# Expert tiles two ahead of their down projection, with filler matmuls, earlier loads and moved side work, in a four-layer gated cross-attention network

**Profile.** The page is one execution under the profiler, slowest core; times in us unless marked ns, Lnnn a source line. Parts: engine busy times, 40 slices in busy tenths (PEclk is TensorE's granted clock), DMA queues, the critical chain, the costliest instruction groups (busy, mean ns, idle before and its releaser), DMA issues.

```text
span 903.8 us, 13407 instructions
## 1 busy us (share of the span) xinstructions
PE 786.9 (87%) x4668; PEld 594.8 (66%) x4668; DVE 541.4 (60%) x1188; ACT 305.0 (34%) x528; POOL 247.1 (27%) x148
## 2 busy tenths in 40 slices
PE   5899797899989999769999997799997689738997
PEld 3667586444568866558888885688885233326886
DVE  5576885677576563335565566655555578566554
ACT  1234222555523202234343433333331266513331
POOL 2505332300144317032222221344440100014441
PEclk9999999899979999969999999899998799957999
DMA  9601157000232100161111001222211000002210
GB/s 326 175 1 52 40 84 103 1 2 3 92 88 70 41 1 18 35 244 36 59 47 46 12 0 37 70 87 87 87 36 70 1 2 2 2 23 70 87 52 24
DMA packets 23133, 52.26 MB, mean 58 GB/s; under 512 B 3251, under 2 KB 7731, under 8 KB 23091
## 3 DMA queue, kind: packets, MB, share of 16 engines
q1 hardware_dynamic: 23091, 51.71, 20.5%
HBM read 49.01 MB, written 2.49 MB: 57 GB/s over the span
## 4 chain that ended last, share of the span: by engine, by line
PE 71%; DVE 16%; issue 5%; ACT 3%; DMA 2%; POOL 2%; SPq 1%; DVEq 0%; ACTq 0%; POOLq 0%
PE ps L959 19%; PE ps L968 10%; PE ps L1921 3%; PE ps L1884 3%; PE ps L1910 2%; PE ps L1302 2%; PE ps L1314 2%; PE ps L1837 2%; PE ps L1365 2%; PE ps L1839 2%; PE ps L1838 2%; PE ps L1622 2%; PE ps L1345 2%; PE ps L1627 1%; PE ps L946 1%
## 5 line engine op out<-in xcount | busy, mean ns | idle before, releaser
L1963 POOL TENSOR_TENSOR l2a_w_rest<-l2a_w,l2a_w_top 128x1536 fp32r<-128x1536 f32 (+1 forms) x16 | 37.9, 2378 | 117.4 <-ACT l2a_w_top L1989 112.4
L1057 POOL TENSOR_TENSOR l2f_w_rest<-slots,l2f_w_top 128x768 fp32r<-128x768 f32 x25 | 52.5, 2102 | 63.6 <-ACT l2f_w_top L1003 51.6
L1450 DVE TENSOR_REDUCE l3x_top<-ps 128x1 f32<-128x512 f32 x64 | 43.3, 689 | 15.5 <-PE ps L1314 15.3
L1450 DVE TENSOR_REDUCE l1x_top<-ps 128x1 f32<-128x384 f32 x64 | 39.1, 622 | 16.7 <-PE ps L1318 16.5
L1057 POOL TENSOR_TENSOR l0f_w_rest<-slots,l0f_w_top 128x768 fp32r<-128x768 f32 x16 | 31.7, 1994 | 49.7 <-ACT l0f_w_top L1003 49.7
L403 PE MATMUL ps<-ident,h 128*128 128x128 f32 x80 | 15.8, 356 | 33.1 <-DVE h L366 30.3
L959 PE MATMUL ps<-h_top,l2f_w_top 128*128 128x512 f32 x100 | 44.2, 442 | 0.0
L1057 POOL TENSOR_TENSOR l3f_w_rest<-slots,l3f_w_top 128x768 fp32r<-128x768 f32 x16 | 33.0, 2068 | 37.2 <-ACT l3f_w_top L1003 35.7
L1107 DVE TENSOR_TENSOR l2f_acted<-l2f_acted,ps 128x512 f32<-128x512 f32 x25 | 17.2, 687 | 43.1 <-PE ps L959 43.1
L2073 DVE COPY l_kT<-ps 128x384 f32<-128x384 f32 x32 | 16.3, 552 | 42.3 <-PE ps L1896 42.3
L959 PE MATMUL ps<-h_rest,l2f_w_top 128*128 128x512 f32 x100 | 40.0, 400 | 0.0
(11 more groups left out here) (486 smaller groups left out, 2413.4 us busy)
## 6 DMA issues: line engine op xcount, KB each, us to landing
slots<-in_moe_w SPq DMA_DIRECT2D x55, 384.0 KB, 3.1
l2a_w<-in_l2a_w SPq DMA_DIRECT2D x8, 768.0 KB, 4.4
k_stack<-in_fp_w SPq DMA_DIRECT2D x8, 384.0 KB, 11.9
k_stack<-l0x_k_bounce SPq DMA_DIRECT2D x12, 256.0 KB
l2a_w<-in_l2a_w SPq DMA_DIRECT2D x8, 256.0 KB, 3.0
z<-in_fp_s SPq DMA_DIRECT2D x4, 384.0 KB
k_stack<-in_fp_s SPq DMA_DIRECT2D x4, 384.0 KB
l0x_k_bounce<-l0x_k_parts SPq DMA_DIRECT2D x3, 512.0 KB, 4.8
```

The source lines that it names most:

```text
L1057: nc.gpsimd.tensor_tensor(w_rest[:, slot, :], slots[:, slot, :], w_top[:, slot, :], ALU.subtract)\
L1450: V.tensor_reduce(top[:, 2 * b + half, h:h + 1], ps[:, bank, 0:width], AX.X, ALU.max)\
L1963: nc.gpsimd.tensor_tensor(w_rest[:, slot, lo:hi], w[:, slot, lo:hi], w_top[:, slot, lo:hi], ALU.subtract).then_inc(cut.sem, 2)
```

**Timings so far.**

| what | value |
|---|---|
| median of 3 runs | 901.05 us (901.03 to 903.02) |
| the profiled execution's own time | 905.89 us |
| its span | 903.8 us |
| mean granted TensorE clock | 0.945 |
| TensorE matmul busy | 786.9 us (87%) |
| VectorE / ScalarE / GpSimd busy | 541.4 / 305.0 / 247.1 us |
| chain that ended last, by engine | PE 71%, DVE 16%, issue 5%, ACT 3% |

**Reference program.**

```python
x = x + tanh(g_xattn[0]) * L0_xattn(layernorm(x), ctx, ...)   # one head of 256
x = x + tanh(g_ffn[0])   * L0_ffn(layernorm(x), ...)          # 4-bit weights, gelu, 2048 hidden units
x = x + tanh(g_xattn[1]) * L1_xattn(layernorm(x), ctx)        # 16 causal heads
x = x + tanh(g_ffn[1])   * L1_ffn(layernorm(x), ...)          # 8 experts of 176, two picked, and a shared one
x = x + tanh(g_xattn[2]) * L2_xattn(layernorm(x), ctx, ...)   # linear attention
x = x + tanh(g_ffn[2])   * L2_ffn(layernorm(x), ...)          # self-attention, then 16 experts, six picked
x = x + tanh(g_xattn[3]) * L3_xattn(layernorm(x), ctx, ...)   # binarized weights, quantized activations
x = x + tanh(g_ffn[3])   * L3_ffn(layernorm(x), ...)          # 8 experts of 256, two picked
# a feed-forward part: inter = act(gate(x)) * up(x), times the router's weight; out = down(inter)
```

**Patch.** In `ffn_stage` TensorE's order becomes gate_up(j + 2), then down(j). There are four activation buffers in place of two; l0f has three PSUM bank pairs, the other parts two, whose up half is free after the first of VectorE's four operations. In l0f ScalarE makes the hidden tile's top in place of VectorE. A further `decode` and the first `dequantize` move into l0's attention, one step each into the gaps of the l0f norm, and the last `decode` is spread over four tiles. The third layer's values move from the l0f norm to the norm of l1's attention, and the last quarter of its keys behind the l0f transposes. The self-attention's weights load when its predecessor's mixing is done, and not when `x` is. Matmuls of zeros (`keep_busy`) stand at the kernel's start, around the norm in l3's output, and ahead of the l3f norm.

```diff
@@ -154,10 +154,19 @@
                          start=False, stop=True, skip_group_check=True)
 
 
+def keep_busy(nc, c, bank, times):
+
+
+    for _ in range(times):
+        nc.tensor.matmul(c.ps[:, bank, :], c.zero_bf[:, 0:P], c.zero_bf[:], start=True, stop=True,
+                         skip_group_check=True)
...
+def decode_step(nc, dve, c, i, step):
+
+
+    V, own, first, second, w = nc.vector, c.own, c.spread, c.z_words, c.codes[i]
+    if step == 0:
+        dve.wait_ge(c.packed_loaded[i].sem, c.packed_loaded[i].at(16))
+        settle(dve, own, V.tensor_scalar(first, w, 0xF0, 12, ALU.bitwise_and, ALU.logical_shift_left))
+    elif step == 1:
+        settle(dve, own, V.scalar_tensor_tensor(out=second, in0=w, scalar=0xF, in1=first, op0=ALU.bitwise_and,
+                                                op1=ALU.bitwise_or))
+    elif step == 2:
+        settle(dve, own, V.scalar_tensor_tensor(out=first, in0=second, scalar=3, in1=second, op0=ALU.logical_shift_left,
+                                                op1=ALU.bitwise_or))
+    else:
+        V.tensor_scalar(w, first, 9, 0x8E008E00 - (1 << 32), ALU.logical_shift_left, ALU.bitwise_and)\
+            .then_inc(c.coded.sem, 1)
+        dve.wait_ge(c.coded.sem, c.coded.at(i + 1))
+
+
+def decode(nc, dve, c, i, first=0, end=4):
+
+    for step in range(first, end):
+        decode_step(nc, dve, c, i, step)
+
+
+def dequantize(nc, dve, c, i, h, rest_ready=None):
+
+
+    V, own = nc.vector, c.own
+    if h == 0:
+        dve.wait_ge(c.scales_loaded[i % 2].sem, c.scales_loaded[i % 2].at(16 * (i // 2 + 1)))
+        if i >= 2:
+            dve.wait_ge(rest_ready.sem, rest_ready.at(2 * i - 2))
+    half = c.codes[i].bitcast(F16).rearrange("p (n h) -> p h n", h=2)
+    pair, sc = c.slots[:, 2 * (i % 2):2 * (i % 2) + 2, :], c.scales[i % 2]
+    own.up(V.tensor_tensor(
+        pair[:, :, 256 * h:256 * h + 256], half[:, h, 0:512].rearrange("p (s n) -> p s n", s=2),
+        sc[:, 0:512].rearrange("p (s n) -> p s n", s=2), ALU.mult))
+    V.tensor_tensor(pair[:, h, 512:768], half[:, h, 512:768], sc[:, 512:768], ALU.mult)\
...
@@ -356,6 +389,8 @@
         if self.rms:
             copy_sums(1)
             c.x_ready(dve)
+        if beside_root is not None:
+            beside_root()
         dve.wait_ge(self.rstd_ready.sem, self.rstd_ready.at(1))
         at = self.roots - TT
         for t in range(TT):
@@ -369,6 +404,8 @@
             for t in range(TT):
                 V.tensor_scalar(self.first_out[:, t, :], src[:, t, :], self.moments[:, t, 0:1], self.rstd[:, t:t + 1],
                                 ALU.subtract, ALU.mult).then_inc(self.first_done.sem, 1)
+        if beside_turn is not None:
+            beside_turn()
         dve.wait_ge(self.turned.sem, self.turned.at(1))
         if self.direct:
             self.evacuate(V, 1, self.c.h_top).then_inc(self.dve_out.sem, 1)
...
+            pe.wait_ge(c.zeroed.sem, c.zeroed.at(9))
+            keep_busy(nc, c, 7, 20)
             pe.wait_ge(c.masks.sem, c.masks.at(5))
             norm.tensor(pe)
             pe.wait_ge(c.early.sem, early)
@@ -623,6 +662,7 @@
             for t in (1, 3):
                 dve.wait_ge(projected.sem, projected.at(5 + t))
                 nc.vector.tensor_copy(vn[:, t, :], ps[:, 4 + t, 0:D]).then_inc(dve_kept.sem, 1)
+            decode(nc, dve, c, 2, 0, 2)
 
             def maximum(t):
                 bank = 2 * (t % 2)
...
             maximum(0)
+            decode(nc, dve, c, 2, 2, 3)
             maximum(1)
             keep_turned(0)
+            decode(nc, dve, c, 2, 3, 4)
+            decode(nc, dve, c, 3, 0, 1)
             keep_turned(1)
-            decode(nc, dve, c, 2)
+            decode(nc, dve, c, 3, 1, 4)
             maximum(2)
             maximum(3)
-            decode(nc, dve, c, 3)
+            decode(nc, dve, c, 4)
             keep_mixed(0)
             add(0)
             add(1)
             keep_turned(2)
             keep_turned(3)
-            decode(nc, dve, c, 4)
             decode(nc, dve, c, 5)
+            decode(nc, dve, c, 6)
             keep_mixed(1)
+            dequantize(nc, dve, c, 0, 0)
             add(2)
             add(3)
             dve.wait_ge(added.sem, added.at(4))
...
@@ -868,14 +914,15 @@
         sem = c.role
         h_top, h_rest = c.h_top, c.h_rest
         w_top, w_rest = sb("w_top", [P, SLOTS, FW], F32R), sb("w_rest", [P, SLOTS, FW], F32R)
-        acted_buf, hidden = sb("acted", [P, 2, T]), sb("hidden", [P, 2, T])
+        acted_buf, hidden = sb("acted", [P, SLOTS, T]), sb("hidden", [P, 2, T])
         hid_top, hid_rest = sb("hid_top", [P, 2, T], F32R), sb("hid_rest", [P, 2, T], F32R)
         factor = sb("factor", [P, 1]) if fp4 else None
         gated_ident = sb("gated_ident", [P, P]) if residual is not None else None
         gated_ready = sem("gated_ready", 0 if residual is None else 1)
         top_ready, rest_ready = sem("top_ready", J), sem("rest_ready", J)
         gated, upped, acted, hidden_ready = sem("gated", J), sem("upped", J), sem("acted", J), sem("hidden_ready", J)
-        downed, multiplied = sem("downed", J - 1), sem("multiplied", 3 * J)
+        downed, multiplied = sem("downed", J - 1), sem("multiplied", J if fp4 else 3 * J)
+        topped = sem("hid_topped", J if fp4 else 0)
         seen_first = name in ("l0", "l2")
         summed, seen = sem("summed", 2), sem("sum_seen", 2 if seen_first else 0)
         added, added_too = sem("added", 1 if last else 2), sem("added_too", 1 if last else 0)
...
@@ -891,13 +938,19 @@
             selected = sb("sel", [P, J * P], BF16)
             sel_loaded = sem("sel_loaded", 16)
 
+        GATE_UP = (0, 2, 6)
+
+        def bank_of(j, phase):
+            return GATE_UP[j % 3] if fp4 else GATE_UP[phase % 2]
+
...
             if context is not None:
-                context.keys(pe)
+                context.keys(pe, 0, 3)
+            if last:
+                keep_busy(nc, c, 6, 24)
             norm.tensor(pe, wait=False)
             if context is not None:
-                context.values(pe)
+                context.keys(pe, 3, 4)
             if beside is not None:
                 pe.wait_ge(beside.kept.sem, beside.kept.at(3))
+            if context is not None:
+                pe.wait_ge(context.kept.sem, context.kept.at(4))
             place_in_sums(nc, c, 4, c.ident[:], c.x)
             if residual is not None:
                 pe.wait_ge(gated_ready.sem, gated_ready.at(1))
...
@@ -942,24 +999,29 @@
 
             def routing(j, slot):
                 if later(j, 2):
-                    pe.wait_ge(hidden_ready.sem, hidden_ready.at(j - 1))
+                    pe.wait_ge(multiplied.sem, multiplied.at(j * 3 - 4))
                 nc.tensor.matmul(ps[:, 6 + slot % 2, :], selected[:, bass.ds(j * P, P)], c.weightT[:],
                                  start=True, stop=True).then_inc(routed.sem, 1)
 
-            def gate_up(j, slot):
-                parity = slot % 2
-                if later(j, 2):
+            def gate_up(j, slot, between=None):
+                bank = bank_of(j, slot)
+                if fp4 and j >= 3:
+                    pe.wait_ge(acted.sem, acted.at(j - 2))
+                    pe.wait_ge(multiplied.sem, multiplied.at(j - 2))
+                elif not fp4 and later(j, 2):
                     pe.wait_ge(acted.sem, acted.at(j - 1))
-                    pe.wait_ge(hidden_ready.sem, hidden_ready.at(j - 1))
+                    pe.wait_ge(multiplied.sem, multiplied.at(j * 3 - 5))
                 pe.wait_ge(rest_ready.sem, rest_ready.at(j + 1))
                 for part, done in ((0, gated), (1, upped)):
                     for k in range(KT):
                         at = k * 2 * P + part * P
                         for a, b in ((w_top, h_top), (w_top, h_rest), (w_rest, h_top)):
-                            last = nc.tensor.matmul(ps[:, 2 * parity + part, :], a[:, slot, at:at + P], b[:, k, :],
+                            last = nc.tensor.matmul(ps[:, bank + part, :], a[:, slot, at:at + P], b[:, k, :],
                                                     start=k == 0 and b is h_top and a is w_top,
                                                     stop=k == KT - 1 and a is w_rest)
                     last.then_inc(done.sem, 1)
+                    if part == 0 and between is not None:
+                        between()
 
             def down(j, slot, final=False):
                 pe.wait_ge(hidden_ready.sem, hidden_ready.at(j + 1))
@@ -974,21 +1036,26 @@
...
 
             def step(j, phase):
+                gate_up(j + 2, (phase + 2) % SLOTS)
                 if not fp4:
-                    routing(j + 1, (phase + 1) % SLOTS)
-                gate_up(j + 1, (phase + 1) % SLOTS)
+                    routing(j + 2, (phase + 2) % SLOTS)
                 down(j, phase)
             gate_up(0, 0)
-            if context is not None:
-                pe.wait_ge(context.kept.sem, context.kept.at(8))
-            gate_up(1, 1)
```

(179 more changed lines are left out.)

23 lines of the change are left out of this document (8 added, 15 removed).

**Predicted.** The prediction took TensorE, 87% busy, as the bound, so only starts, ends and stalls could shorten. Its terms 9 + 4 + 3 + 4 + 4 = 24 us gave 877 us, with a range of 863 to 890 us.

**Outcome.** The edit saved 3.3% of the run time.

The changed kernel takes 872.38 us (median of 4 runs, 870.51 to 875.80) against 902.03 us before; the ratio is 0.9674, with a 95% interval of 0.9653 to 0.9696. That is 29.7 us less, inside the range that was given. The profiled execution of the changed kernel took 875.8 us, the slowest of its four.

What follows compares the result with a forecast made beforehand.

Steps and rivals of the forecast that it cites:

- The experts' starts: Second and third layers' experts: of TensorE's waits of 4.0 and 4.5 us, 3 us were counted as returned.
- the third gate-up must itself wait for a weight tile that GpSimd cuts only after the router: Second and third layers' experts: reason given for counting only 3 us of the 4.0 and 4.5 us waits.
- The steady tiles: Middle of an expert stage: matmuls follow without a gap, so the new order cannot shorten these tiles.
- The 4-bit stage: First feed-forward part: two tiles ahead, ScalarE's copy and decoding moved out return about 9 us of 10.7 us waits.
- the rival in the prediction: Side work not hidden: extra decoding delays l0's attention 10.7 us, values and zero matmuls cost too; about 917 us; slower 0.03.
- The moved values: Third layer's values, 6.91 us of matmuls, move into the next attention's norm, where TensorE idles: 4 us net.
- The earlier weights of the self-attention: Self-attention's first matmul waited 5.5 us for cut weights; loading them earlier returns 4 us.
- the norm as the limit: Self-attention's start: with weights loaded earlier, only the norm limits the first matmul; 4 us gained.
- The zero matmuls: Ahead of the last experts: zero matmuls in an idle norm avoid a lower granted clock; 4 us.
- as much again: Last layer: beside 1.6 us in the experts' first 24 matmuls, the same in the next matmuls and the norm.
- The mechanism that the prediction gave: Last experts: first 24 matmuls took 7.24 us, 12 later 2.80 us, from a lower clock after an idle norm; 1.6 us returns.

**Why the time came out right, and most of its terms did not.**

The main cause of the 29.7 us is the order of the tiles in the expert stages: with gate and up one tile ahead of down there again, and everything else as changed, the kernel took 888.1 us against 872.4 us. That is 15.8 us, more than half of the gain. The prediction had 877 us with a range of 863 to 890 us, and the time lies in it; but the terms of the sum erred in both directions and cancelled, which is luck. Undone one at a time, the experts' order was worth 15.8 us, the 4-bit stage's order 1.4 us (within the scatter) and the zero matmuls 4.5 us, and the moved decoding cost 5.2 us. That makes 16.5 us; the other 13 us were not undone, and the stage times below put most of them on the 4-bit stage and the moved values.

- **The experts' starts were counted at 3 us; the order alone is worth 15.8 us.** The step that failed: "the third gate-up must itself wait for a weight tile that GpSimd cuts only after the router", so that most of the wait would stay. In the trace after, in the second layer's experts, GpSimd's cut of the third and fourth tiles starts at 246.01 us and takes 3.63 us for the two, and the third gate-up starts at 248.09 us, right behind the routing matmuls; the split hidden tile, four VectorE instructions behind the router, comes only at 251.6 us. The gate-up fits into that gap. In the third layer's experts it did wait for the cut, but only 0.3 us. The change also put these cuts ahead of GpSimd's addition of biases in the second layer's experts; what the order gains without that was not tried. The waits that the gate-up fills are 12.0 us over the three stages, measured with the order undone, and the prediction took the waits as the whole price. The stages grew by 16.3 us. The other 4.3 us (no sharp figure, as stages with the same order differed by up to 1.7 us between traces) go with the clock: in the 8 us behind the wait the granted clock was 0.61, 0.74 and 0.79 before, a mix of TensorE's two levels (1.2 and 2.4 GHz), 1.00 in all three after, and 0.79, 0.71 and 1.00 with the order undone. Not all of the low clock came of these waits: in the second and in the last layer's experts it was 0.75 and 0.77 before already ahead of them, and in the last layer's it still is 0.77 there. The prediction also left out the last experts' wait (3.1 us with the order undone). The steady tiles were rightly left out: 4.46 us each in both kernels.
- **The 4-bit stage was counted at 9 us, for the new order and VectorE's lighter load together; it gained 11.3 us, mostly without the order.** With one tile ahead again in this stage alone, the time was 873.7 us and the stage 72.7 us, against 70.3 us with the order and 81.6 us before. So the order gives 2.4 us of the stage, and the other edits give 8.9 us. VectorE's lighter load is the likely cause of these (60.78 us busy in the stage before, 40.46 us after), but only a part of it was shown: with one block of decoding put back into the stage, step by step, it took 72.4 us, so moving that block out gave 2.1 us. How the rest divides between ScalarE's copy, the spreading of the steps and the further buffers was not tried.
- **The first attention was counted at nothing, and it lost time.** With the old places of its decoding, and the moved block spread over the 4-bit stage, the kernel took 867.2 us: the moved decoding costs 5.2 us net in the time. In the trace after, the stretch from the second projection to the start of the third layer's keys grew from 35.6 to 45.1 us; in four other runs with the same decoding it was 41.2 to 45.1 us, and with the old places 35.7 us. It was the rival in the prediction (the extra decoding delays the first attention), priced there at 10.7 us. It came true for this one place, and in part for a reason that was not seen: three steps ran while GpSimd split the keys, and took 3.96, 2.52 and 3.64 us where they otherwise take 0.55 to 0.96 us. With these steps alone moved behind the maxima the time was 869.4 us, 3.0 us less, in a range that overlaps the changed kernel's; the further block of decoding, wherever it stands, is the likely rest of the loss.
- **The moved values were counted at 4 us; it was 5.6 us.** From the start of the third layer's keys to the first gate-up of the 4-bit stage the time fell from 16.5 to 10.9 us, the new place of the keys' last quarter included, and the next attention, which took the values over, did not grow (96.9 to 96.1 us).
- **The earlier weights of the self-attention were counted at 4 us; they cost 1.7 us.** From the output projection of the linear attention to the first projection it is 14.9 us before and 16.7 us after, and 16.7 us in each of the five other runs that kept this part. The prediction took the norm as the limit and did not see that the change slows the norm: GpSimd, in order, spends 3.42 us on the weights' rest before the norm's root. With the root first it is 14.9 us again, and VectorE's four norm instructions, beside that rest, take 4.39 us in place of 1.38 us. The gain would need the rest to be over before the norm begins; that was not tried.
- **The zero matmuls were counted at 4 us for those ahead of the last experts; all of them are worth 4.5 us, elsewhere.** The prediction named 1.6 us and "as much again", which is 3.2 us and not 4 us. Without any of them the kernel took 876.8 us. The mechanism that the prediction gave, a higher clock in the last experts' first 24 matmuls, fell: these took 7.24 us before, 7.26 us after and 7.25 us without the zero matmuls. In the 5.2 us in which the last zero matmuls end, the granted clock is 1.00 (0.50 in the idle stretch there before), but in the next 5.8 us, where the norm is transposed, it is 0.71, and it is 0.77 in the first 7.3 us of the experts. The first projection of the kernel gained, 9.43 to 7.13 us, and so did the last output part, 25.2 to 22.7 us from the last attention's final transposes to those of the next norm.

**What to carry to other kernels.**

A wait at a stage's start is filled by the next independent tile if its inputs are ready before the awaited result; compare the two times, and add to the wait what the clock loses behind it. An idle slot of VectorE is not free for work on SBUF while GpSimd runs: look at what GpSimd does in that slot. When several changes are joined, a right sum proves no term: undo them one by one.

**What was not expected of the hardware.**

VectorE was held up for the length of GpSimd's instructions. A VectorE step on 128x768 integers in SBUF took 3.96 us and ended 0.41 us after a GpSimd instruction of 4.07 us did (26.44 and 26.03 us); alone it took 0.55 us. The norm's four instructions took 4.39 us in place of 1.38 us beside a GpSimd instruction of 3.42 us. GpSimd lost less: its last step of the key split took 4.65 us beside VectorE's steps and 4.07 us in the kernel before. A maximum read from PSUM took 0.96 us during the same GpSimd work (29.04 us) as without it. The Trainium skill, "SBUF — State Buffer", section "SBUF: two separate sides", states that a VectorE operation in a two-port mode, or with two SBUF inputs beside a GpSimd operation that reads SBUF, shares a port pair with GpSimd as an exclusive lock: whichever starts first has it for the whole instruction, and the other blocks. The trace agrees, by VectorE's 3.96, 4.39 and 0.96 us ahead of that sentence; in which mode VectorE's operations ran it does not show.

Which step is caught differs between executions: in another run with the same decoding code the three steps took 0.82, 4.71 and 1.47 us, and the first gate-up started at 69.7 us, not 74.6 us. The changed kernel spread over 5.3 us (870.5 to 875.8 us); with the decoding back in its old places the spread was 1.6 us (866.8 to 868.4 us). That the collisions make the spread fits this, and was not shown by itself.
